# Attention two steps behind the scan, values with the exponentials as moving data, and three unread matmuls per step

**Profile.** The page is one execution under the profiler, slowest core; times in us unless marked ns, Lnnn a source line. Parts: engine busy times, 40 slices in busy tenths (PEclk is TensorE's granted clock), DMA queues, the critical chain, the costliest instruction groups (busy, mean ns, idle before and its releaser), DMA issues. The chain is left out here.

```text
span 482.3 us, 5986 instructions; the slowest of 8 cores (475.6 to 482.3 us)
## 1 busy us (share of the span) xinstructions
PE 404.0 (84%) x2055; PEld 300.0 (62%) x2055; DVE 324.5 (67%) x615; ACT 219.0 (45%) x452; POOL 225.1 (47%) x164
## 2 busy tenths in 40 slices
PE   5998334699989999989998859688868998799997
PEld 3443123577777777777776724456645977696665
DVE  2989941677778687778777697889997323543422
ACT  2649611235344434344435114879943623571311
POOL 8553971286868787878788870005820000000000
PEclk9889855557595757595759567889999879999999
DMA  8704443333333333332310400310066814000000
GB/s 217 239 7 147 146 115 145 95 95 88 87 89 87 91 84 91 86 97 79 87 45 0 177 0 0 99 77 0 1 239 179 301 67 174 1 1 0 2 0 11
DMA packets 19984, 42.77 MB, mean 89 GB/s; under 512 B 4169, under 2 KB 13394, under 8 KB 18674
## 3 DMA queue, kind: packets, MB, share of 16 engines
q1 hardware_dynamic: 19954, 42.40, 28.4%
HBM read 37.99 MB, written 4.39 MB: 88 GB/s over the span
## 5 line engine op out<-in xcount | busy, mean ns | idle before, releaser
L507 POOL TENSOR_TENSOR Y<-Y,PROD 128x1024 f32<-128x1024 f32 x32 | 75.3, 2355 | 51.1 <-DVE PROD L1022 51.1
L497 POOL TENSOR_TENSOR scan_mem<-DTU,QTC 128x1024 f32<-128x1024 f32 x32 | 75.4, 2356 | 1.2 <-DVE DTU L997 1.2
L1014 DVE TENSOR_TENSOR_SCAN DA<-decays,scan_mem 128x1024 f32<-128x1024 f32 x32 | 73.0, 2280 | 4.2 <-ACT decays L645 2.6
L1276 PEld LDWEIGHTS bank<-ATTN,PRT 128*128 128x128 f32 x384 | 66.3, 265 | 1.0 <-ACT PRT L664 0.9
L1276 PE MATMUL bank<-ATTN,PRT 128*128 128x17 f32 x384 | 66.1, 316 | 0.6 <-ACT PRT L664 0.6
L1003 DVE TENSOR_REDUCE MX<-bank 128x2 f32<-128x512 f32 x32 | 22.1, 689 | 54.4 <-PE bank L1276 54.4
L1276 PE MATMUL bank<-KST,QST 128*128 128x128 f32 (+1 forms) x128 | 36.7, 403 | 21.3 <-DMA KST<-k_parts 19.5
L645 ACT ACTIVATE decays<-UD,A 128x510 f32<-128x510 f32 x64 | 41.4, 680 | 23.3 <-DVE DA L1014 17.0
L664 ACT ACTIVATE PRT<-bank 128x512 f32<-128x512 f32 x32 | 19.1, 597 | 56.2 <-PE bank L1276 56.2
L1276 PEld LDWEIGHTS bank<-KST,QST 128*128 128x128 f32 x128 | 29.0, 278 | 24.0 <-DMA KST<-k_parts 20.5
L1276 PE MATMUL bank<-QST,KST 128*128 128x512 f32 x64 | 41.0, 641 | 0.2 <-ACT MR L657 0.2
(11 more groups left out here) (347 smaller groups left out, 860.7 us busy)
## 6 DMA issues: line engine op xcount, KB each, us to landing
QTC<-rows_b SPq DMA_DIRECT2D x16, 512.0 KB, 4.0
QST<-q_parts SPq DMA_DIRECT2D x64, 64.0 KB, 2.4
KST<-k_parts SPq DMA_DIRECT2D x128, 32.0 KB, 2.3
WEA<-we_dram SPq DMA_DIRECT2D x4, 768.0 KB, 10.3
QK<-wkv_dram SPq DMA_DIRECT2D x1, 2048.0 KB, 9.0
WQ<-wq_dram SPq DMA_DIRECT2D x1, 2048.0 KB, 8.1
UD<-wo_dram SPq DMA_DIRECT2D x1, 2048.0 KB, 8.5
X<-x_dram SPq DMA_DIRECT2D x1, 1024.0 KB, 7.8
```

Source lines behind the costliest of these rows:

```text
L497: pool.tensor_tensor(DBU[:, half].rearrange("p (k n) -> p k n", k=KD), DTU[:, :, cs], BROW[:, i % 2, cs].unsqueeze(1).broadcast_to([P, KD, ...
L507: pool.tensor_tensor(ys, ys, PROD[:, m % 2].rearrange("p (k b) l -> p k (b l)", k=KD), ALU.add).then_inc(ev("y_acc"), 1)
L1014: dve.tensor_tensor_scan(ST.rearrange("p g l -> p (g l)"), decays[:], DBU[:, m % 2], 0.0, ALU.mult, ALU.add).then_inc(ev("scan"), 1)
L1276: return pe.matmul(o, l, r, start=start, stop=stop)
```

**Old kernel.**

| what | before |
|---|---|
| median of 3 runs | 483.52 us (481.61 to 485.09) |
| the profiled execution, its own time | 484.0 us |
| its span on the slowest core (6) | 482.3 us |
| TensorE / VectorE / ScalarE / GpSimd busy | 84% / 67% / 45% / 47% |
| granted TensorE clock, 100 to 140 us | 0.66 |
| granted clock, 140 to 180, 180 to 220, 240 to 260 us | 0.64, 0.71, 0.66 |
| granted clock, 320 to 482 us (TensorE busy 142.61 of 162 us) | 0.96 |
| the 12 records of one unit's values, at high and at low clock | 1.46 us, 2.69 us |
| `bank<-identf,MXR` (f32, 2 matmuls of 128 columns in 4 records), at high clock | 0.66 us |
| 5 unread bf16 matmuls of 512 columns, at low clock | 2.25 us |
| first and last scan begin; the attention's quantisation begins | 89.46, 268.38; 276.06 us |

**Computes.**

```python
attn = jnp.einsum('bhsd,bhtd->bhst', q, k) / np.sqrt(D)          # q, k, v: B=4, H=16, S=256, D=16
attn = jnp.where(causal[None, None], attn, NEG_INF)
attn = jax.nn.softmax(attn, axis=-1)
out = jnp.einsum('bhst,bhtd->bhsd', attn, v)
...
def step(state, inp):                                            # 256 steps of time, 16 states
    d, b, c, u = inp
    dA = jnp.exp(d[..., None] * A)
    state = state * dA + (d * u)[..., None] * b[:, None, :]
    y = jnp.einsum('bdn,bn->bd', state, c)
    return (state, y)
```

**Change tried.**

- `values` keeps a head's values (128x17) as weights and streams the exponentials (256 or 128 columns) past them; the output is turned, heads on partitions. Every two units `heads_out` copies it to SBUF, `heads_turned` transposes it, and `attention_out` divides (16 smaller ones instead of 8).
- A stack is read by 3 DMAs instead of 12, from parts laid out for it; the parts are written by 6 DMAs per batch (24 in all) instead of 8.
- The scan starts first: attention unit `s` is worked on in step `m = s + 2`, and the maxima come in steps 0, 1 and 2, two units each. The loop has 34 steps.
- `keep_clock(3, KT0_BANK)`: three unread bf16 matmuls of 512 columns ahead of every unit's transposed scores.
- The maxima's rows are in the attention's output bank, `MX` has two buffers, and some banks and semaphores change.

```diff
-LEAD = 5
+LEAD, OFF = 5, 2
@@ stacks
-                for j in range(2):
-                    for rep in range(2):
-                        row = 64 * j + 32 * rep
-                        sp.dma_start(QSR[v % 4][row:row + 32, :, j, :].bitcast(F32), q[j]
-                                     ).then_inc(ev("stack%d" % (v % 2)), 16)
-                        for w in range(2):
-                            sp.dma_start(KSR[v % 4][row + w:row + 32:2, :, :].bitcast(F32), k[j, rep::2]
-                                         ).then_inc(ev("stack%d" % (v % 2)), 16)
+                for j in range(2):
+                    sp.dma_start(QSR[v % 4][64 * j:64 * j + 64, j].bitcast(F32),
+                                 parts[0][b, n, j].rearrange("d w u t -> (d w) (u t)").unsqueeze(0).broadcast_to(
+                                     [2, 2 * HD, 2 * S])).then_inc(ev("stack%d" % (v % 2)), 16)
+                sp.dma_start(KSR[v % 4].bitcast(F32), parts[1][b, n].rearrange(
+                    "j r d u t -> (j r d) (u t)").unsqueeze(1).broadcast_to([64, 2, 2 * S])
+                             ).then_inc(ev("stack%d" % (v % 2)), 16)
@@ ScalarE
+            for m in range(2 * NS + OFF):
+                s = m - OFF
+                g = (s + 1) // GP
+                turnover = s % GP == GP - 1 and 0 < g < NGRP
...
+                elif s >= 2 and s % 2 == 0:
+                    heads_out(s // 2 - 1)
+                if m + 1 < 2 * NS:
+                    decay(m + 1)
...
+                if 0 <= s < NPAIR:
+                    for kt in range(2):
+                        exponentials(s, kt)
@@ VectorE
-            for n in range(LEAD):
-                maxima(n)
             for m in range(2 * NS):
                 scan(m)
                 read_out(m)
-                if m + LEAD < NPAIR:
-                    maxima(m + LEAD)
-                if m >= GP and m % GP == 0:
-                    attention_out(m // GP - 1)
+                for n in (range(2 * m, 2 * m + 2) if m < 3 else (m + LEAD - OFF,)):
+                    if n < NPAIR:
+                        maxima(n)
+                s = m - OFF
+                if s >= 2 and s % 2 == 0:
+                    attention_out(s // 2 - 1)
@@ TensorE
+                keep_clock(3, KT0_BANK)
...
                 for j in range(2):
-                    h = 2 * hp + j
-                    for qt in range(2):
-                        at = (qt * 2 * GP + 2 * u + j) * (HD + 1)
-                        for k in range(1 + qt):
-                            first = k * 2 * S + (j * P if k else j * S + qt * P)
-                            ins = mm(bank[O_BANK][:, at:at + HD + 1], PX[:, s % 2, first:first + P],
-                                     V[:, 2 * b + k, h, :], k == 0, k == qt)
+                    h = 2 * (n // 2 + PAIRS // 2 * u) + j
+                    row = 32 * (2 * u + j)
+                    o = bank[O_BANK][row:row + HD + 1, 0:S]
+                    mm(o, V[:, 2 * b, h, :], PX[:, s % 2, j * S:(j + 1) * S], True, False)
+                    ins = mm(o[:, P:], V[:, 2 * b + 1, h, :], PX[:, s % 2, 2 * S + j * P:2 * S + (j + 1) * P], False, True)
                 ins.then_inc(ev("o_mm"), 1)
+            def heads_turned(g):
+                pe.wait_ge(ev("o_out"), g + 1)
+                for qt in range(2):
+                    ins = pe.transpose(bank[O_BANK][:, qt * P:(qt + 1) * P], OV[:, qt * P:(qt + 1) * P],
+                                       identf[:])
+                ins.then_inc(ev("o_t"), 1)
...
+            for m in range(2 * NS + OFF):
+                s = m - OFF
...
+                if m < 2 * NS:
+                    c_rows(m)
+                if s > 0:
+                    values(s - 1)
+                if turnover:
+                    max_rows(g, 0)
+                if s == 0:
+                    for j in range(3):
+                        max_rows(0, j)
+                for n in (range(2 * m, 2 * m + 2) if m < 3 else (m + LEAD - OFF,)):
+                    if n < NPAIR:
+                        scores(n)
+                if turnover:
+                    max_rows(g, 1)
+                if s >= 2 and s % 2 == 0:
+                    heads_turned(s // 2 - 1)
+                if s >= 0:
+                    scores_t(s)
+                if turnover:
+                    max_rows(g, 2)
```

More of the change, by code:

```diff
@@ L49 @@
 NGRP = NPAIR // GP
-LEAD = 5
+LEAD, OFF = 5, 2
+PART = 64
 KT0_BANK, KT1_BANK, O_BANK, C_BANK = 2, 3, 4, 5
 DECAY_BANKS = (6, 7)
+V_BANKS = (2, 3, 0, 5)
 WO_BANKS = (4, 5, 0, 1)
@@ L140, in decoder @@
         PX = PRT[:, 0:2 * 3 * S].rearrange("p (a n) -> p a n", a=2)
-        MX = sb("MX", [P, 2, 2 * GP])
-        MXR = sb("MXR", [P, 2, 3, 32])
+        MX = sb("MX", [P, 2, 2, 2 * GP])
+        MXR = sb("MXR", [P, 2, 3, 2 * GP])
         MR = sb("MR", [P, 2, 2 * P], BF16)
-        LESS = sb("LESS", [96, 96], BF16)
+        LESS = sb("LESS", [P, 6 * GP], BF16)
         mx = sb("mx", [P, 4, 2])
-        rden = sb("rden", [P, 2, 2 * GP])
+        rden = sb("rden", [P, 2, 4])
         W0 = QT
@@ L245, in decoder @@
         ST = scratch[:, 0:KD * 2 * S].rearrange("p (g l) -> p g l", l=S)
-        QSR = [w[:].rearrange("p (a u j q) -> p a u j q", a=2, u=2, j=2)[:, a] for w in (
+        QSR = [w[:].rearrange("p (a j u q) -> p a j u q", a=2, j=2, u=2)[:, a] for w in (
             QST0, over("QST1", "QK", [P, 2 * GP * S], F32R)) for a in range(2)]
@@ L319, in _, with split_out @@
             get("gqk_wg", gqk_wg[:])
-            def split_out(c, n, tile, part):
-                sp.dma_start(parts[n].rearrange("(k p) w t -> w p k t", k=KD)[part, :, :, c * 512:c * 512 + 512],
-                             tile[:, :, c * 512:c * 512 + 512]).then_inc(ev("parts%d" % c), 16)
+            def split_out(b, n, tile, part):
+                ts = slice(b * S, (b + 1) * S)
+                if n == 0:
+                    sp.dma_start(parts[0][b, :, :, :, part].rearrange("v j d k t -> (v j d) k t"), tile[:, :, ts]
+                                 ).then_inc(ev("parts%d" % (b % 2)), 16)
+                else:
+                    for k in range(KD):
+                        sp.dma_start(parts[1][b, :, :, part, :, k].rearrange("v j d t -> (v j) d t"), tile[:, k, ts]
+                                     ).then_inc(ev("parts%d" % (b % 2)), 16)
             def b_scratch(c):
@@ L341, in stacks @@
                     sp.wait_ge(ev("st_mm"), 4 * (v - 3))
-                b, us = v // 4, slice(2 * (v % 4), 2 * (v % 4) + 2)
-                q, k = (parts[n].rearrange("(u j d) w t -> j (d w) u t", j=2, d=HD)[:, :, us, b * S:(b + 1) * S]
-                        for n in range(2))
+                elif v >= 2:
+                    sp.wait_ge(ev("s_mm"), 4 * (v - 2) + 1)
+                b, n = v // 4, v % 4
                 for j in range(2):
-                    for rep in range(2):
-                        row = 64 * j + 32 * rep
-                        sp.dma_start(QSR[v % 4][row:row + 32, :, j, :].bitcast(F32), q[j]
-                                     ).then_inc(ev("stack%d" % (v % 2)), 16)
-                        for w in range(2):
-                            sp.dma_start(KSR[v % 4][row + w:row + 32:2, :, :].bitcast(F32), k[j, rep::2]
-                                         ).then_inc(ev("stack%d" % (v % 2)), 16)
+                    sp.dma_start(QSR[v % 4][64 * j:64 * j + 64, j].bitcast(F32),
[4 more added lines that the diff above has]
+                             ).then_inc(ev("stack%d" % (v % 2)), 16)
             b_scratch(0)
@@ L359, in _, with parts_out @@
             b_row(1)
[L360 to L374, removed]
+            def parts_out(b):
+                if b % 2 == 0:
+                    sp.wait_ge(ev("hi"), 2 * b + 2)
+                split_out(b, 0, QHI.bitcast(F32), 0)
+                if b % 2 == 0:
+                    sp.wait_ge(ev("lo"), 2 * b + 2)
+                split_out(b, 0, QT, 1)
+                if b % 2 == 0:
+                    sp.wait_ge(ev("hi"), 2 * b + 4)
+                split_out(b, 1, KHI.bitcast(F32), 0)
+                if b % 2 == 0:
+                    sp.wait_ge(ev("lo"), 2 * b + 4)
+                split_out(b, 1, KT, 1)
+            parts_out(0)
+            parts_out(1)
+            sp.wait_ge(ev("parts0"), 16 * 6)
+            sp.wait_ge(ev("zero"), 1)
+            stacks(0)
+            stacks(1)
+            parts_out(2)
+            parts_out(3)
+            sp.wait_ge(ev("parts0"), 16 * 12)
+            sp.wait_ge(ev("parts1"), 16 * 12)
+            sp.wait_ge(ev("zero"), 2)
+            sp.wait_ge(ev("dt_sum"), KD)
+            stacks(2)
+            stacks(3)
             for s in range(0, 2 * NS, 2):
@@ L377, in _ @@
                     b_row(s // 2 + 2)
-                if s // 2 + 4 < NPAIR // 2:
-                    stacks(s // 2 + 4)
+                v = (s - OFF) // 2 + 4
+                if 4 <= v < NPAIR // 2:
+                    stacks(v)
             sp.wait_ge(ev("st_mm"), 2 * NPAIR)
@@ L444, in _ @@
```

(140 more changed lines are left out.)

43 lines of the change are left out of this document (22 added, 21 removed).

**Outcome.** New time over old: 1.051, so slower.

The changed kernel takes 509.2 us (median of 4 runs, 508.06 to 519.99) against 484.3 us for the kernel before on the same chip (481.61 to 486.53): 1.051 times the time, interval 1.043 to 1.058. Slower by 5%, where 461 us had been forecast. On two other chips, used for the experiments, the kernel before took 499.0 and 498.7 us; the mean granted clock of its slowest cores was 0.71 to 0.77 there, against 0.79 in the trace of core 6 here, and runs are compared within a chip.

A forecast was written before the change was run, and what follows sets the result against it. The prediction took TensorE, through its low clock, to bound the loop. Shorter steps (-15 us), an earlier scan start (-12) and a longer end (+5) summed to -22 us, giving 461 us, range 447 to 477.

The forecast's parts named there:

- only relieve the queue: Stack reads: fewer of them were said to ease the queue and nothing more; no time was counted for them.
- The unread matmuls: TensorE, each loop step: three matmuls of 0.45 us add 1.35 us at the low clock, about 0.65 us at the high one.
- The clock: TensorE in the loop: more streaming was expected to hold the granted clock high, where it had been 0.64 to 0.71.
- the stretch taken as a model: From 320 to 482 us, where TensorE was busy 88% and the clock was 0.96; the loop was expected to do likewise.
- The step: Loop: mean step 5.3 us against 5.77, from 4.9 us for a plain step; over 31 steps 15 us less.
- The values of a unit: TensorE in the loop: expected to stay near their time, 1.3 to 2.0 us at the high clock against 1.46 us.
- a turnover: Loop: adds about 2 us to a plain step of 4.9 us, once in four steps.
- The start: Before the loop: the first scan no longer waits for five units' maxima and begins some 12 us earlier.
- The end: Behind the last scan: two more units of attention follow, giving back about 5 us; after the loop nothing changes.
- The other side as told: Loop: clock stays near 0.65, step some 7 us, 39 us more less 7 us: 515 us; slower given 0.11.

**Why the prediction was wrong.**

**What decided: how long a stack of queries and keys takes to land.** Forecast were 461 us against 484, measured were 509.2. The step that failed was the sentence that the fewer stack reads "only relieve the queue". Each of two query reads per stack has a broadcast of 2 as its outermost dimension, and the trace shows its 2 KB packets on two of the 16 DMA engines (DMA share 0.13). TensorE waited 35.2 us for the stacks from 110 to 280 us, where it had not waited for them in the loop before. With only these reads split into four of 32 rows each, same bytes, the kernel took 464.3 us where the change took 525.3 us on the same chip, and the kernel before 498.7 us: without the fault the change is a gain of 7%, with it a loss of 5%.

**The time that a stack has.** The prediction did not ask when a stack is wanted. Before the change, 12 small reads took 7.6 us to issue and 2.4 us to land, also some 10 us:

```profile
167.18 0.31 SPq L348 DMA_DIRECT2D QST<-q_parts  x1
...
173.61 1.19 SPq L351 DMA_DIRECT2D KST<-k_parts  x2
```

Nobody waited in the loop: the buffer came free in a step's transposed scores, and the stack was wanted behind them two steps later. The change puts the scores ahead of the transposed scores. That leaves two steps less the 4.8 us between the start of the one and the end of the other, which is 6.7 us at the old pace of 5.77 us a step, for 9.8 us of reading. So two steps stretched to 9.8 + 4.8 = 14.6 us. With the scores put behind again and the slow reads kept, core 0 no longer waited for a stack in the loop and the kernel took 486.5 us, on a chip where the kernel before takes 499.0 us. Either repair lifts the wait; the reads' is worth more, 0.931 against 0.979 of the kernel before.

**The unread matmuls: a part of the loss.** The forecast counted them at 0.65 us a step and credited them with the clock. With the slow reads kept and the unread matmuls left out, the slowest core took 493.0 us, 13.7 us less than in the change (on another chip, with 202 to 205 us behind the loop against 202 to 208). They stand between the start of the scores and the end of the transposed scores, so in a kernel that waits for its stacks their time is added to each cycle of some 14 us.

**The clock: right in direction.** The granted clock rose as forecast, to 0.83 to 0.87 from 100 to 220 us against 0.64 to 0.71, even with TensorE idle a third of the time; the stretch taken as a model had 0.96. That the streamed exponentials do it was not tested, as no run put the old product with the values back. The unread matmuls alone do not: with the reads spread and without them the clock was 0.91 to 0.96 from 100 to 180 us on core 6 and 0.77 to 0.82 on six others, and the kernel took 460.4 us, 4.4 us less than with them.

**The step: too long.** With the reads spread a step is 4.67 us at full clock and 4.95 us on the cores at 0.81 to 0.82, not 5.3 us. The values of a unit were sized at 1.3 to 2.0 us at the high clock, and their 8 records take 0.84 us. At full clock GpSimd's two operations are then the floor: it was busy 40.00 of 40 us, and its records, 2.35 and 2.37 us long, start 4.67 us apart by pairs. The forecast's own terms, 4.9 us and a turnover of 2 us once in four steps, give 5.4 us and not 5.3; that is 3 us in all and not the miss.

**The start: right in direction, the size off.** Forecast was the scan 12 us earlier. The first scan starts 24.4 us earlier, but the next ones wait for stacks and B rows, so the fifth is 14.4 us ahead. With the reads spread the fifth begins at 92.5 instead of 100.6 us (core 0).

**The end: right for the change.** 5 us were to be given back by the two units behind the last scan; 6.3 us were. Nothing was to change after the loop, and from the quantisation on core 6 took 207.6 us against 206.2 before. With the reads spread that part took 217 to 221 us at a lower clock (0.77 to 0.80), which the forecast did not foresee.

**The other side as told** was a clock that stays near 0.65 and 515 us; its own terms, 1.75 us on a step of 5.77, would make 7.5 us a step and some 530 us. The measured time came out near 515 for another reason; the trace, with the clock at 0.83 to 0.87, refutes the mechanism.

**What to carry to other kernels.**

A DMA's outermost dimension is part of its cost: when several reads are merged into one by a leading broadcast, look at how many DMA engines it leaves, by the DMA share while only that read runs. When a loop's order is changed, write down for each ring of buffers when a buffer comes free and when the next load is wanted, and compare that span with the time from first issue to last landing; 10 us were harmless before this change and set the pace after it. Fewer issues need not be faster loads: 3 reads took 9.8 us here, where 12 had taken 10.

**What the runs showed of the hardware that was not expected.**

Products into different 32-row strips of the bank overlap. The timeline of TensorE in the changed kernel at the high clock:

```profile
189.34 0.41 PE L1321 MATMUL bank<-PRT,ATTN 128*17 128x256 f32 x2 [0.60 <-ACT PRT L691]
189.47 0.29 PE L1321 MATMUL bank<-identf,MXR 128*24 128x128 f32 x1
189.56 0.39 PE L1321 MATMUL bank<-PRT,ATTN 128*17 128x256 f32 x2
189.59 0.38 PE L1321 MATMUL bank<-identf,MXR 128*24 128x128 f32 x2
189.78 0.29 PE L1321 MATMUL bank<-PRT,ATTN 128*17 128x128 f32 x2
```

The values of a unit's two heads and the rows of the maxima go to different partitions and run at once. The maxima's records start between those of the values, though the program issues them behind, and the two records of each pair of values (x2) start 0.01 us apart, which fits one of each head. 768 f32 columns of values take 0.84 us, where 256 f32 columns of the maxima alone took 0.66 us before the change. The ends of matmuls are modelled in such a record, but the starts show it too: the next product starts 0.77 us after the first value (185.24, 186.01), and before the change 0.49 us after the first of the maxima (183.20, 183.69). The Trainium skill ("TensorE: Matmul & The Clock Gate", section "Part 3: Packing small matmuls — row/col tiling") says that matmuls on different tiles of the array run concurrently; these rows agree.

A transfer confined to two engines also delays what is issued behind it: the B row, 512 KB on all engines, took 9.0 us to land behind the confined reads and 4.2 us behind the spread ones. It goes in 128 packets of 4 KB, and of the one that follows the reads at 184.78 us 112 have started by 191 us, none starts from 191 to 193 us, and the last 16 start from 193 us on: two sixteenths of them, the share of two engines.
